# Row maxima of the windowed attention from a block diagonal of keys, 32 queries at a time

### Which function is being tuned?

```python
def _mha(x, w_in, b_in, w_out, b_out, num_heads):
    q, k, v = jnp.split(x @ w_in.T + b_in, 3, axis=-1)      # then split into heads, q scaled
    scores = jnp.einsum('...qhd,...khd->...hqk', q, k)
    probs = jax.nn.softmax(scores, axis=-1)
    out = jnp.einsum('...hqk,...khd->...qhd', probs, v).reshape(lead + (L, E))
    return out @ w_out.T + b_out

g = _mha(x, w_in_g, b_in_g, w_out_g, b_out_g, 16)           # x: 8 x 256 x 128
xb = x.reshape(Bn, 16, 16, E)                               # windows of 16 tokens
l = _mha(xb, w_in_l, b_in_l, w_out_l, b_out_l, 16).reshape(Bn, Sn, E)
return jnp.concatenate([g, l], axis=-1) @ w_f.T + b_f
```

### Which lines change?

The maxima of the local halves are no longer taken from `kst` and `qbd`. ScalarE also writes the local keys (`k_all`) and the local queries (`q_of`, two copies in which every other window of 16 is zero) to SBUF. A block diagonal `kbd` is made from the keys: eight copies, each zero but for one head of 64 rows, by VectorE for half 0 and by GpSimd for the others. A matmul of 32 queries (two windows) against 16 keys by eight heads, 64 rows deep, accumulated over the two copies, gives 128 columns; four such stand in four column groups. A half takes two banks, reduced by one instruction each, in place of eight. The order at the start changes: maxima of half 0 come before its loads, and those of half 1 go between the chunks of half 0. The new buffers lie in the places of constants and weights of later stages, which are loaded in half 12; `o_nrm` has one buffer in place of two.

```diff
-    banks = [16 if kind_of(v) == "g" else 8 for v in range(HALVES)]
+    banks = [16 if kind_of(v) == "g" else 2 for v in range(HALVES)]
+    for v in range(4, HALVES, 2):
+        add(v - 3, 0, ("diagonal", v))
+    add(12, 2, ("rest",))
-    ev = [("xt", 0)] + [("proj", 0, part) for part in "kqv"] + [("load", 0)]
-    ev += [("proj", 1, part) for part in "kqv"] + [("load", 1), ("load", 2)]
-    ev += maxima(0) + [("minus", 0), ("shift", 0)] + maxima(1) + [("minus", 1), ("shift", 1)]
+    ev = [("xt", 0)] + [("proj", 0, part) for part in "kq"] + [("diagonal", 0), ("proj", 0, "v"), ("load", 0)]
+    ev += [("proj", 1, part) for part in "kq"] + maxima(0) + [("minus", 0), ("proj", 1, "v"), ("shift", 0), ("diagonal", 2)]
+    ev += [("load", 1), ("load", 2)]
-            ahead = spread[c * len(spread) // chunks[v]:(c + 1) * len(spread) // chunks[v]]
+            ahead = spread[2 * c:2 * c + 2]
+            if v == 0:
+                ahead = ahead + maxima(1)[(0, 2, 7, 12)[c]:(2, 7, 12, 16)[c]]
...
+        if v == 0:
+            ev += [("minus", 1), ("shift", 1)]
...
+                elif e[0] == "diagonal" and e[1] > 0:                  # GpSimd
+                    v = e[1]
+                    pool.wait_ge(k_copied, v // 4 + 1)
+                    pool.wait_ge(own_ready, 1)
+                    pool.wait_ge(work_mm, filled[("max", v - 2, 1)])
+                    at = HT * (v // 2 % 2)
+                    for h in range(AH // 2):
+                        ins = nc.gpsimd.tensor_scalar(kbd[:, h, :], k_all[:, at:at + HT], own_head[:, h:h + 1], None, ALU.mult)
+                    ins.then_inc(diagonal_later, 1)
...
+                        nc.vector.tensor_reduce(mx_l[:, :, AH // 2 * n:AH // 2 * (n + 1)],
+                                                bank[:, 0:HT].rearrange("p (t h k) -> p t h k", t=2, k=WIN), AX_X, ALU.max
+                                                ).then_inc(max_done, 1)
...
+                    if kind_of(u) == "l" and k == "k":                 # ScalarE
+                        nc.scalar.activation(k_all[:, :], bank[:, :], ACT.Identity, bias=wa[:, at:at + 1]).then_inc(k_copied, 1)
+                    elif kind_of(u) == "l":
+                        for i in range(2):
+                            nc.scalar.activation(q_of[i][:, :, i, :], bank[:, :].rearrange("p (n w t) -> p n w t", w=2, t=WIN)[:, :, i, :],
+                                                 ACT.Identity, bias=wa[:, at:at + 1]).then_inc(q_copied, 1)
...
+            def window_maxima(bank, u, b, n):                          # TensorE
+                pe.wait_ge(*diagonal_ready(2 * u + 2 * b))
+                pe.wait_ge(q_copied, u + 2)
+                rows = slice(64 * n, 64 * n + 64)
+                for t in range(2):
+                    for i in range(2):
+                        for j in range(4):
+                            pair = (HT * b + P * t) // (2 * WIN) + j
+                            first = P * t + 2 * WIN * j + WIN * i
+                            out = bank[32 * j:32 * j + 32, P * t:P * (t + 1)].rearrange("p (h k) -> p h k", h=AH // 2)
+                            ins = pe.matmul(out, q_of[i][rows, pair, :, :].rearrange("p w t -> p (w t)"), kbd[rows, :, first:first + WIN],
+                                            start=(i == 0), stop=(i == 1), skip_group_check=True)
+                return ins
```

More of the change, by code:

```diff
@@ L253, in attention_stage @@
     first_chunk = [sum(chunks[:v]) for v in range(HALVES + 1)]
-    first_bank = [sum(banks[:v]) for v in range(HALVES + 1)]
+    max_count = {e: n + 1 for n, e in enumerate(e for e in events if e[0] == "max")}
     keys = []
@@ L288, in attention_stage @@
         lo = {k: sb(f"a_{k}lo", [P, UT], F32R) for k in "kq"}
-        mx = sb("a_mx", [P, 2 * AJ, AG])
+        later = lambda name, first, n: mem[name][:, first:first + n]
+        kbd = later("w_rest", 0, AH // 2 * HT).rearrange("p (h t) -> p h t", h=AH // 2)
+        q_of = [later("const", P + UT * i, UT).rearrange("p (n w t) -> p n w t", w=2, t=WIN) for i in range(2)]
+        k_all = later("const", P + 2 * UT, UT)
+        in_head, own_head = sb("a_in_head", [P, AH]), sb("a_own_head", [P, AH // 2])
+        mx, mx_l = sb("a_mx", [P, 2 * AJ, AG]), sb("a_mx_l", [P, 2, AH])
         ml = sb("a_ml", [P, 2 * AJ, 2, AG], F32R)
@@ L297, in attention_stage @@
         o_rec = sb("a_o_rec", [P, UT])
-        o_nrm = [sb(f"a_o_nrm{i}", [P, UT]) for i in range(2)]
+        o_nrm = sb("a_o_nrm", [P, UT])
         w_out = {k: sb(f"a_w_out_{k}", [P, E]) for k in KINDS}
@@ L319, in attention_stage @@
         max_done = sem("max_done")
+        own_ready = sem("own_ready")
+        q_zeroed = sem("q_zeroed")
+        k_copied, q_copied = sem("k_copied"), sem("q_copied")
+        diagonal_first, diagonal_later = sem("diagonal_first"), sem("diagonal_later")
         hi_ready, lo_ready = sem("hi_ready"), sem("lo_ready")
@@ L356, in read, with max_step, diagonal_ready @@
             if kind == "max":
-                return max_done, first_bank[key[1]] + key[2] + 1
+                return max_done, max_count[key]
             return {"xt": ln.xt_ready, "next_xt": ln_next.xt_ready, "shift": mrow_ready, "fuse": x_done}[kind], key[1] + 1
[L360 to L364, removed]
+        def max_step(n):
+            return n // 8, n % 8 // 2, 2 * (n % 2)
+        def diagonal_ready(v):
+            return (diagonal_first, 1) if v == 0 else (diagonal_later, v // 2)
         @block.sync
@@ L417, in _ @@
                         sp.dma_start(wa[:, first:], dram["w_att"][:, first:]).then_inc(w_out_loaded, 16)
-                        sp.dma_start(const[:, P:], dram["const"][:, P:]).then_inc(mem["rest_loaded"], 16)
-                        sp.dma_start(mem["w_rest"][:, :], dram["w_rest"]).then_inc(mem["rest_loaded"], 16)
+                elif e[0] == "rest":
+                    sp.wait_ge(work_mm, filled[("max", HALVES - 2, 1)])
+                    sp.dma_start(const[:, P:], dram["const"][:, P:]).then_inc(mem["rest_loaded"], 16)
+                    sp.dma_start(mem["w_rest"][:, :], dram["w_rest"]).then_inc(mem["rest_loaded"], 16)
                 elif e[0] == "shift":
@@ L423, in _ @@
                     sp.wait_ge(mrow_ready, v + 1)
+                    sp.wait_ge(qk_loaded[v % 4], 80 * (v // 4 + 1))
                     for j in range(AJ):
@@ L461, in _ @@
             nc.gpsimd.memset(ln.eps[:, :], EPS).then_inc(eps_set, 1)
+            for i in range(2):
+                nc.gpsimd.memset(q_of[i][:, :, 1 - i, :], 0.0).then_inc(q_zeroed, 1)
             nc.gpsimd.memset(qbd[0][:, 2:4, :, :].bitcast(F32), 0.0).then_inc(zeroed, 1)
@@ L481, in _ @@
                     pool.wait_ge(rec_loaded, 16 * (b + 1))
-                    if b >= 2:
-                        pool.wait_ge(work_mm, filled[("fuse", b - 2)])
-                    nc.gpsimd.tensor_tensor(o_nrm[b % 2][:, :], o_val[:, :], o_rec[:, :], ALU.mult
+                    if b >= 1:
+                        pool.wait_ge(work_mm, filled[("fuse", b - 1)])
+                    nc.gpsimd.tensor_tensor(o_nrm[:, :], o_val[:, :], o_rec[:, :], ALU.mult
                                             ).then_inc(o_scaled, 1)
@@ L495, in _ @@
                     ln.normalise_on_vector(dve, chain, 0)
+            dve.wait_ge(ident_loaded, 16)
+            chain.after(nc.vector.tensor_reduce(in_head[:, :], ln.ident.rearrange("p (h d) -> p h d", d=AD), AX_X, ALU.add))
+            nc.vector.tensor_tensor(own_head[:, :], in_head[:, 0:AH // 2], in_head[:, AH // 2:AH], ALU.add).then_inc(own_ready, 1)
             for e in events:
@@ L521, in _ @@
                     bank = in_bank(dve, e)
[L522 to L525, removed]
+                    if kind_of(v) == "g":
+                        qt, g, j = max_step(n)
+                        nc.vector.tensor_reduce(mx[:, AJ * qt + j:AJ * qt + j + 2, g],
+                                                bank[:, :].rearrange("p (h k) -> p h k", h=2), AX_X, ALU.max
+                                                ).then_inc(max_done, 1)
+                    else:
+                        nc.vector.tensor_reduce(mx_l[:, :, AH // 2 * n:AH // 2 * (n + 1)],
+                                                bank[:, 0:HT].rearrange("p (t h k) -> p t h k", t=2, k=WIN), AX_X, ALU.max
+                                                ).then_inc(max_done, 1)
+                elif e == ("diagonal", 0):
+                    dve.wait_ge(k_copied, 1)
+                    dve.wait_ge(own_ready, 1)
+                    for h in range(AH // 2):
+                        ins = nc.vector.tensor_scalar(kbd[:, h, :], k_all[:, 0:HT], own_head[:, h:h + 1], None, ALU.mult)
+                    ins.then_inc(diagonal_first, 1)
@@ L526, in _ @@
                 elif e[0] == "minus":
                     v = e[1]
-                    dve.wait_ge(max_done, first_bank[v + 1])
+                    dve.wait_ge(max_done, max(max_count[("max", v, n)] for n in range(banks[v])))
```

(43 more changed lines are left out.)

### What does the profiler show before the change?

The page is one execution under the profiler, slowest core; times in us unless marked ns, Lnnn a source line. Parts: engine busy times, 40 slices in busy tenths (PEclk is TensorE's granted clock), DMA queues, the critical chain, the costliest instruction groups (busy, mean ns, idle before and its releaser), DMA issues. The chain is left out here.

```text
span 511.7 us, 8306 instructions
## 1 busy us (share of the span) xinstructions
PE 414.8 (81%) x3008; PEld 249.7 (49%) x3008; DVE 301.9 (59%) x702; ACT 238.8 (47%) x478; POOL 61.7 (12%) x83
## 2 busy tenths in 40 slices
PE   0738899999999999999994289927999999657991
PEld 0436655666666665767543223414555556442330
DVE  7337555676666767676633227486564676741747
ACT  1210346565656565556583046676613422215554
POOL 9500000321000000000100000000551011100000
PEclk9965589999999999999997589975999999969996
DMA  6279545564885568563022030000000000003002
GB/s 200 90 238 300 184 125 153 149 141 116 234 241 144 140 205 216 145 163 103 26 70 87 20 84 1 2 0 1 0 1 1 1 1 1 1 12 73 0 1 83
DMA packets 37305, 48.00 MB, mean 94 GB/s; under 512 B 5072, under 2 KB 26192, under 8 KB 36688
## 3 DMA queue, kind: packets, MB, share of 16 engines
q1 hardware_dynamic: 37264, 47.47, 33.2%
HBM read 26.75 MB, written 19.14 MB: 90 GB/s over the span
## 5 line engine op out<-in xcount | busy, mean ns | idle before, releaser
L523 DVE TENSOR_REDUCE a_mx<-a_work 128x2 f32<-128x512 f32 (+1 forms) x192 | 124.6, 688 | 54.9 <-PE a_work L717 54.9
L602 ACT ACTIVATE a_probs<-a_st 128x512 f32<-128x512 f32 x192 | 103.5, 597 | 35.5 <-PE a_st L634 23.2
L717 PE MATMUL a_work<-a_kst,a_qbd 128*128 128x256 f32 (+1 forms) x512 | 99.1, 312 | 9.8 <-DMA a_qbd<-scratch_parts 9.8
L717 PEld LDWEIGHTS a_work<-a_kst,a_qbd 128*128 128x128 f32 x512 | 85.1, 211 | 35.2 <-issue 19.4
L634 PE MATMUL a_st<-a_qbd,a_kst 128*128 128x512 f32 x128 | 51.2, 419 | 2.1 <-ACT a_probs L602 2.1
L654 PE MATMUL a_pv<-a_probs,a_vx 128*32 128x256 f32 x512 | 40.9, 391 | 0.4 <-ACT a_probs L602 0.4
L484 POOL TENSOR_TENSOR a_o_nrm<-a_o_val,a_o_rec 128x512 f32<-128x512 f32 x8 | 10.2, 1277 | 170.7 <-DMA a_o_rec<-scratch_r 158.8
L638 PE MATMUL a_st<-a_qbd,a_kst 128*128 128x512 f32 x64 | 29.2, 482 | 1.3 <-ACT a_probs L602 0.9
L1306 DVE TENSOR_TENSOR r_masked<-r_s,const 128x1024 f32<-128x1024 f32 x16 | 19.4, 1215 | 17.8 <-PE r_s L1445 17.8
L634 PEld LDWEIGHTS a_st<-a_qbd,a_kst 128*128 128x128 f32 x128 | 23.0, 188 | 8.4 <-ACT a_probs L602 6.0
L156 PE MATMUL a_work<-const,ln_xn 128*128 128x128 f32 x32 | 7.8, 390 | 23.8 <-DVE ln_xn L142 23.5
(11 more groups left out here) (165 smaller groups left out, 638.4 us busy)
## 6 DMA issues: line engine op xcount, KB each, us to landing
a_kst<-scratch_parts SPq DMA_DIRECT2D x16, 512.0 KB, 4.3
a_qbd<-scratch_parts SPq DMA_DIRECT2D x64, 128.0 KB, 4.6
scratch_parts<-a_khi SPq DMA_DIRECT2D x16, 256.0 KB, 3.1
scratch_parts<-a_qhi SPq DMA_DIRECT2D x16, 256.0 KB, 3.5
scratch_o<-a_o_raw SPq DMA_DIRECT2D x8, 512.0 KB, 2.8
scratch_parts<-a_klo SPq DMA_DIRECT2D x8, 256.0 KB, 3.0
scratch_parts<-a_qlo SPq DMA_DIRECT2D x8, 256.0 KB, 3.8
a_o_rec<-scratch_r SPq DMA_DIRECT2D x8, 256.0 KB, 3.4
```

The costliest lines, as they stand in the source:

```text
L523: nc.vector.tensor_reduce(mx[:, AJ * qt + j:AJ * qt + j + heads, g], bank[:, :].rearrange("p (h k) -> p h k", h=heads), AX_X, ALU.max).the ...
L602: nc.scalar.activation(probs[n % 4][:, 512 * half:512 * (half + 1)], st[m % 3][:, :], ACT.Exp, scale=A_SCALE).then_inc(probs_ready, 1)
L717: ins = pe.matmul(bank[:, width * i:width * (i + 1)], q[:, g, j + i, at:at + P], k[:, g, own], start=True, stop=True)
```

### How long did it take before?

| | before |
|---|---|
| time, median of 3 runs | 512.88 us (512.28 to 513.5) |
| profiled execution, its own time | 513.54 us |
| span of its profile | 511.7 us |
| TensorE matmul busy | 414.8 us (81%) |
| TensorE weight load busy | 249.7 us (49%) |
| VectorE busy | 301.9 us (59%) |
| ScalarE busy | 238.8 us (47%) |
| GpSimd busy | 61.7 us (12%) |
| mean granted TensorE clock | 0.902 of full |

### Faster or slower?

Change in run time: +1.2%.

The changed kernel took 519.17 us (median of 4 runs, 517.68 to 520.5) against 512.58 us for the kernel before (4 runs). The ratio is 1.0117, 95% interval 1.0073 to 1.016: it is slower. The profiled execution took 518.74 us, its span 516.9 us, at a mean granted clock of 0.894. In a later comparison, of 10 runs with 16 of the kernel before, the ratio was 1.0078 (1.0050 to 1.0105); an eleventh run of the changed kernel, 524.54 us, fell in a slower state and is not in that ratio.

What follows compares the result with a forecast made beforehand. The prediction took TensorE to bound the steady attention stage. From 512.9 us it subtracted 17 us for six steady halves and 10 us for the start, giving 486 us, range 477 to 497.

Steps and rivals of the forecast that it cites:

- what the change takes from TensorE there shortens the stage: Steady attention stage: TensorE, 29.76 of 30 us busy, is the limit, so 3.3 us less work per half shortens the stage.
- six steady halves: Local halves in the steady attention stage: each was to gain 2.8 us, 17 us in all.
- The old form: Local maxima before the change: 32 matmuls a half, priced at 4.6 us of TensorE busy time.
- The new form: Local maxima after the change: 32 plain float32 matmuls a half, priced at 1.3 us like the local probability product.
- strongest way to end slower: Local maxima: 64-row column groups run one after another, 8.9 us a half; with a lost start gain, about 539 us.
- The allowance for ScalarE: Steady halves: exponentials, 599 ns each, come near TensorE's chunk, so 2.8 us of the 3.3 us counts.
- The start: Start of the attention stage: scores begin near 40 us, the second half at 63 us instead of 73.09; 10 us gained.
- the GpSimd products: Block diagonal for local maxima: eight products of roughly 0.7 us each have a whole global half to run in.
- The later load of the remaining weights: Weights for later stages, loaded later: needed only after the attention stage, so no cost was counted.

### Why was the prediction wrong?

It forecast 486 us, 26 us faster; the kernel became 6.6 us slower, by the first comparison. A half is 256 tokens of the attention stage, in chunks of two scores, two exponentials and their products; a local half computes two banks of the new maxima for the next local half, and six such halves were to win 17 us and the start 10 us.

**The main cause of the measured outcome** is the place of the two new banks: both stand in chunk 0 of the local half, ahead of its first product and of the transposes of the next half's shift (its negated maxima). ScalarE works in the order of the program's list, and its next instruction is the cast of those transposes; its wait for them rose from 1.39 to 2.92 us, with the next scores ready meanwhile. So a half without projections stayed at 9.60 us, though TensorE had less to do in it, and one with projections grew from 12.36 to 13.56 us. With both banks moved behind that product and those transposes, and nothing else, a half without projections fell from 9.60 to 8.20 us, the attention stage ended 7.9 us sooner, and the kernel took 510.4 us against 514.3 us for the kernel before, a ratio of 0.991 (0.9876 to 0.9945). With one bank each in chunks 1 and 2 it took 508.3 us against 513.8 us. The prediction costed the work that was taken away and did not look at the order of what was left.

**The step "what the change takes from TensorE there shortens the stage" failed.** TensorE was 99% busy, but the next limit lay close behind. With the local maxima left out of the old kernel altogether from half 4 on, a half without projections fell from 9.60 to 7.74 us, where TensorE and ScalarE wait on each other, and the six steady halves together by 8.3 us. Two of them ended in a longer wait for the next half's shift; were all at 7.74 us, or 11.11 us with projections, the gain would be about 10.9 us by our estimate. So with the rest of the order as it was, no form of the maxima could have won the 17 us forecast for them. The trace of the kernel before showed this limit: its half 14, which has no maxima to compute for a later local half, took 7.74 us. With the change as made the six halves grew by 2.3 us (64.04 to 66.38).

**The old form was priced too high:** 4.6 us a half, from the busy time of its matmuls as a group. Without them TensorE's busy time in a half fell by 2.79 us only. Busy times of groups overlap: in half 6 of the kernel before, four of the maxima's matmuls begin at 150.06 us and take 0.56 us, and the next score begins at 150.46 us.

**The new form was priced too low:** 1.3 us for 32 matmuls, read off the local products by counting 336 records as 336 matmuls. A plain float32 matmul leaves two records in this trace: the local products, 256 in the program, have 512. The new form's 32 matmuls are 64 records, 2.16 us of busy time as placed. The saving of TensorE's busy time was thus 9.60 - 8.89 = 0.71 us a half in place of 3.3. The forecast's strongest way to end slower, 64-row column groups one after another at 8.9 us a half, is not what happened.

**The allowance for ScalarE was right in kind and too small.** The forecast cut the 3.3 us a half to 2.8 us because the exponentials come near. ScalarE is busy for only about half of a local half (5.05 of 9.60 us before), so it was not its work but its order that counted. Its extra copies of keys and queries were left out of the sum. In the two steady halves with projections the change cost 1.2 us each; with the maxima gone from both kernels 0.58 us of it remained, and ScalarE's busy time there was 8.00 us against 6.70 us.

**The start: 10 us forecast, 1.9 us gained at the second half's first score, 0.9 us at the third's.** The first scores at "near 40 us" were right (40.35). The length of the first half was mis-sized: the second was to follow 23 us later, at 63 us, and followed 30.9 us later, at 71.23. By stretch in the changed kernel's trace (start:end, length, busy us of TensorE, its weight loads, VectorE, ScalarE and GpSimd with their counts, granted clock, DMA share, GB/s):

```profile
40.35:47.50 7.15, 7.15 (x72) 4.65 (x72) 1.57 (x4) 1.08 (x2) 0.00 (x0) 0.50 0.98 256
47.50:55.40 7.90, 7.06 (x35) 4.74 (x34) 4.94 (x11) 1.57 (x3) 0.00 (x0) 0.50 0.98 244
55.40:66.40 11.00, 8.34 (x79) 5.29 (x79) 7.58 (x15) 5.41 (x13) 7.24 (x8) 0.99 0.42 130
66.40:71.23 4.83, 0.38 (x3) 0.10 (x3) 0.71 (x4) 0.36 (x1) 0.00 (x0) 0.79 0.11 38
```

The second half's global maxima begin at 45.95, when their load has come; TensorE works at half clock (0.50, 1.2 GHz) to 55.4; then global maxima, projections and products follow one another at full clock to 66.4, with TensorE busy for 8.34 of 11 us, and the open wait for the shift takes most of the last 4.8 us. With the global maxima put ahead of the first scores again, which hides that wait, the second half began at 75.10 us, later still. So hiding the wait in this way wins nothing; what the half clock and the late load cost was not tried by itself.

**Sound was** that the GpSimd products that make the block diagonal are off the path: they took 0.93 us each in place of 0.7, and no wait of TensorE in the steady part is put down to them.

**What stays open:** the stage accounts for 3.05 us of the difference between the two traces: the start gave 0.9 us, local halves 2 to 12 cost 2.3 us, half 7 0.8 us (it ends in a wait of 0.73 us for the shift of half 8, which is placed later than before), half 13 0.5 us and the last half 0.3 us. The last two are not the maxima's: with these left out of the changed kernel they cost 0.6 and 0.5 us. The later load of the remaining weights, put at nothing in the forecast, runs in half 13 now (DMA share 0.57, before 0.15); but in the kernel with one bank each in chunks 1 and 2 it ran there too (0.55), and half 13 took the 14.39 us of the kernel before. So that cause is open. The later stages, whose code is unchanged, took 240.2 to 244.4 us in eight traces, and in one execution of the changed kernel the clock fell to half inside the attention stage and cost 4.6 us (3.2 us in the one execution with the old order at the start). How often that happens, and so how much of the 6.6 us it is, was not measured.

### What carries over to other kernels?

Before taking work from a full engine, ask what the next limit is, and price a group of instructions by what the engine does without it, not by the group's busy time. Look first for a stretch of the trace that lacks the work already, as half 14 does here; else leave the work out once to learn the ceiling. Where engines take instructions in order, fillers belong behind the instruction that releases the other engine, not ahead of it: the same two banks cost or saved time by their place alone (1.008 to 1.012 and 0.991 of the kernel before). Count a matmul's records against the program before you use them as a price.

### What did the runs show of the hardware?

- Two banks of the new maxima next to each other ran 64 records in 1.56 us; with a score between them each bank of 32 took 1.08 us. The two banks use different halves of the array's rows; whether that is why was not tried.
- TensorE's clock fell to half, 1.2 GHz, in the middle of the attention stage in one trace of the changed kernel, when it had been busy for 13.85 of 15 us and then for 4.42 of 4.5 us; in the kernel before, busy for 14.76 of the same 15 us, it stayed at 2.4 GHz. The Trainium skill ("TensorE: Matmul & The Clock Gate", What's actually happening) says that the throttled state is the default and that activity releases it. These two traces agree with that in kind, for the clock fell in the one with less activity. Three traces of nearly the same work show how small a difference goes with it: the wait ahead of half 8 was 0.73 us in the first one of the changed kernel, where the clock stayed full, 0.99 us in the second, and 1.31 us with the old order at the start; in the latter two half 8 ran at a mean clock of 0.62 and 0.69. Whether the wait decides it was not tried.
- A VectorE instruction of 16 elements a partition, 0.17 us alone, took 1.30 us beside a GpSimd multiplication (of the attention's outputs, which the kernel before has too) that ran over the same time. From the trace of the kernel with one bank each in chunks 1 and 2, VectorE first:

```profile
147.77 0.17 DVE L585 SCALAR_TENSOR_TENSOR a_ml<-a_mx,a_ml 128x16 fp32r<-128x16 f32 x1
147.98 1.30 DVE L584 TENSOR_SCALAR a_ml<-a_mx 128x16 fp32r<-128x16 f32 x1
```

```profile
147.97 1.28 POOL L518 TENSOR_TENSOR a_o_nrm<-a_o_val,a_o_rec 128x512 f32<-128x512 f32 x1 [16.47 <-issue]
```

  The shift's transposes waited for it, and that half took 9.17 us in place of the 8.73 us of two others. The Trainium skill ("SBUF — State Buffer", SBUF: two separate sides) says that the two engines share a pair of ports under an exclusive lock that one of them holds for a whole instruction, where VectorE runs in a mode with two ports or reads two inputs from SBUF; the row agrees with such a lock, with 1.30 against 1.28 us, though no run here shows the mode. Seven more instructions of the slow one's line took 0.27 to 0.78 us beside a GpSimd one in that trace, and each ended 0.03 us after it; four that overlapped one took 0.17 to 0.20 us, so the lock does not show in every overlap.
